# Five groups of unequal size, a pausing gather for the first, and a product ring of its own in a DLRM interaction kernel

**Profiler page.** The page is one execution under the profiler, slowest core; times in us unless marked ns, Lnnn a source line. Parts: engine busy times, 40 slices in busy tenths (PEclk is TensorE's granted clock), DMA queues, the critical chain, the costliest instruction groups (busy, mean ns, idle before and its releaser), DMA issues.

```text
span 1356.7 us, 17588 instructions
## 1 busy us (share of the span) xinstructions
PE 1306.8 (96%) x7024; PEld 461.3 (34%) x7024; DVE 931.0 (69%) x803; ACT 83.4 (6%) x137; POOL 604.4 (45%) x646
## 2 busy tenths in 40 slices
PE   1699999999999999999999999999999999999999
PEld 0233333333333333333333333333333333333333
DVE  0367778877635877788744678777864577788870
ACT  0000000000000000000000000000000000000001
POOL 6777772554424455555432455555542345510000
PEclk9799999999999999999999999999999999999999
DMA  4222231222212222222211222222221122211100
GB/s 160 47 65 66 66 78 56 58 65 69 54 29 54 56 58 60 74 57 61 74 33 30 54 77 57 57 78 58 57 57 50 30 56 77 58 46 59 40 1 0
DMA packets 33463, 77.40 MB, mean 57 GB/s; under 512 B 12068, under 2 KB 12580, under 8 KB 33256
## 3 DMA queue, kind: packets, MB, share of 16 engines
q1 hardware_dynamic: 12768, 55.13, 13.2%
q0 software_dynamic: 20480, 21.01, 8.0%
q10 hardware_dynamic: 136, 0.14, 0.0%
HBM read 76.22 MB, written 0.01 MB: 56 GB/s over the span
## 4 chain that ended last, share of the span: by engine, by line
PE 89%; issue 4%; POOL 3%; DVE 3%; DMA 0%; ACT 0%; DVEq 0%
PE Ups L321 50%; PE Zps L331 27%; PE Ups L342 7%; POOL stage L221 3%; DVE P L280 3%; PE Ups L349 2%; PE Ups L308 2%; PE Ups L355 1%; DMA idx<-ids 0%; DMA stage<-tbl,idx 0%; ACT V L234 0%; DVEq L186 0%; ACT ys L259 0%
## 5 line engine op out<-in xcount | busy, mean ns | idle before, releaser
L280 DVE TENSOR_TENSOR P<-Ups,V 128x1024 f32<-128x1024 f32 x800 | 930.8, 1218 | 388.1 <-PE Ups L321 384.5
L221 POOL DMA_INDIRECT stage<-tbl,idx x640 | 603.8, 943 | 591.4 <-DVE P L280 458.1
L321 PE MATMUL Ups<-V,wf 64*128 64x512 f32 x3200 | 768.3, 612 | 11.1 <-ACT V L234 6.1
L321 PEld LDWEIGHTS Ups<-V,wf 64*128 64x128 f32 x3200 | 288.4, 187 | 443.4 <-DVE P L280 221.8
L331 PE MATMUL Zps<-P,sel 128*32 128x512 f32 x3200 | 384.6, 598 | 0.0
L331 PEld LDWEIGHTS Zps<-P,sel 128*32 128x32 f32 x3200 | 83.6, 109 | 269.4 <-issue 146.4
L342 PE MATMUL Ups<-z,w1s 128*128 128x512 f32 x224 | 99.6, 598 | 0.0
L234 ACT COPY V<-Ups 128x512 f32<-128x512 f32 x80 | 46.9, 586 | 765.4 <-PE Ups L308 765.4
L308 PE MATMUL Ups<-ident,stage 128*128 128x128 f32 x320 | 54.6, 295 | 36.6 <-DMA stage<-tbl,idx 36.6
L308 PEld LDWEIGHTS Ups<-ident,stage 128*128 128x128 f32 x320 | 35.0, 145 | 98.2 <-DVE P L280 50.1
L342 PEld LDWEIGHTS Ups<-z,w1s 128*128 128x128 f32 x224 | 41.5, 190 | 58.3 <-issue 48.2
(11 more groups left out here) (7 smaller groups left out, 0.8 us busy)
## 6 DMA issues: line engine op xcount, KB each, us to landing
wf<-w_units SPq DMA_DIRECT2D x80, 640.0 KB, 4.0
stage<-tbl,idx POOLq DMA_INDIRECT x640, 2.5
w1s<-w SPq DMA_DIRECT2D x1, 1792.0 KB, 11.1
w2s<-w SPq DMA_DIRECT2D x1, 512.0 KB, 12.1
idx<-ids SPq DMA_DIRECT2D x1, 320.0 KB, 3.0
z<-dense_t ACTq DMA_DIRECT2D x4, 32.0 KB, 1.8
y<-ys ACTq DMA_DIRECT2D x4, 2.0 KB
w3s<-w SPq DMA_DIRECT2D x1, 1.0 KB, 11.7
```

Of the source, the lines that this page charges most:

```text
L221: pool.indirect_dma_start(out=stage[:, m % STAGE_SLOTS, t, D * f:D * f + D], out_offset=None, in_=tables[field][:, :], in_offset=bass.Indi ...
L280: dve.tensor_tensor(P[:, n % P_SLOTS, :, :], Ups[:, slot, :, :], v, ALU.mult).then_inc(mul_done, 1)
L321: last = pe.matmul(Ups[:, slot, b, :], wf[rows, c % W_SLOTS, u * W_COLS:(u + 1) * W_COLS], V[rows, g % 2, pair, :], start=True, stop=True)
```

**Old kernel.**

| what | value |
|---|---|
| time, median of 3 runs | 1358.81 us (1358.69 to 1358.99) |
| the profiled execution's own time | 1358.74 us |
| its span in the profile | 1356.7 us |
| TensorE (PE) busy | 1306.8 us, 96% |
| VectorE (DVE) busy | 931.0 us, 69%, 1218 ns for one product |
| GpSimd (POOL) busy | 604.4 us, 45%, 943 ns for one gather |
| ScalarE (ACT) busy | 83.4 us, 6% |
| TensorE busy in 0 to 34 us, 34 to 68 us, 68 to 102 us | 5.99, 21.60, 31.70 us |
| granted clock in these three stretches | 1.00, 0.76, 0.94 |

**Task.**

```python
e = jnp.stack([tbl_f[ids[:, f]] for f in range(40)], axis=1)   # 2048 x 40 x 64
vi, vj = e[:, i_idx, :], e[:, j_idx, :]                        # 780 pairs of fields
viW = jnp.einsum('bpd,pde->bpe', vi, W)                        # W: 780 x 64 x 64
z = jnp.einsum('bpe,bpe->bp', viW, vj)                         # 2048 x 780
h = jnp.concatenate([z, dense_ctx], axis=1)                    # 2048 x 796
h = jnp.maximum(h @ W_top1 + b_top1, 0.0)                      # 796 x 512
h = jnp.maximum(h @ W_top2 + b_top2, 0.0)                      # 512 x 256
y = h @ W_top3                                                 # 256 x 1
```

**Modification.** The groups get 256, 384, 512, 512 and 384 rows, and instructions work on that many columns. Within the first group GpSimd waits, before it issues the gathers of a pair, until all gathers of the pair before have landed. The two PSUM banks of `Zps` become one bank `Zps` and one bank `Tps`; transposes and network layers write to `Tps` (the last group's first six layer steps write to `Ups` instead), and the three `Ups` slots hold units alone. `STAGE_SLOTS` falls from 6 to 5, and the positions of gathers and transposes come from a table of points (gather number, unit). The diff, cut to its core:

```diff
-GROUPS = 4
-GB = B // GROUPS
-TILES = GB // P128
+SIZES = (256, 384, 512, 512, 384)
+GROUPS = len(SIZES)
+GB = max(SIZES)
...
-U_SLOTS, P_SLOTS, STAGE_SLOTS = 3, 12, 6
-BATCH = 4
-PACE = 6.4
-RAMP_UNITS, UNITS_PER_PAIR, PAIR_LEAD = 112, 10, 18
+U_SLOTS, P_SLOTS, STAGE_SLOTS = 3, 12, 5
+BATCH, LAG = 4, 4
+LAND_UNITS = 4
+def gathers(m):
+    return 2 * SIZES[m // PAIRS] // P128
+PACE = ((2 * PAIRS * SIZES[0] // P128, 134), (113, 200), (200, 322), (256, 400), (360, 530), (PAIRS * B // 64, 880))
+def gather_after(m, i):
+    at = sum(gathers(x) for x in range(m)) + i
+    for (g0, u0), (g1, u1) in zip(PACE, PACE[1:]):
+        if g0 <= at < g1:
+            return u0 + (at - g0) * (u1 - u0) // (g1 - g0)
+    return 0
+def boundary(n):
+    return n + (BATCH - 1 - n) % BATCH + 0.5
 def tr_at(m):
     g, r = divmod(m, PAIRS)
+    first = g * NU + START[PAIRS - 1 - r]
     if g == 0:
-        first = START[PAIRS - 1 - r]
-        return first - 0.5 + 0.01 * r if r < 9 else min(first - 4.5, PACE * m - 16)
-    return RAMP_UNITS + UNITS_PER_PAIR * (m - PAIRS) + PAIR_LEAD + 0.3
+        return first - 0.5 + 0.01 * r if r < 14 else min(first - 4.5, 102 + 8.5 * (r - 14))
+    return min(boundary(gather_after(m, gathers(m) - 1) + LAND_UNITS), first - 1.5) + 0.0001 * r
...
         Ups = ctx.enter_context(nc.psum_tensor("Ups", [P128, U_SLOTS, 2, GB], fp32))
-        Zps = ctx.enter_context(nc.psum_tensor("Zps", [P128, 2, GB], fp32))
+        Tps = ctx.enter_context(nc.psum_tensor("Tps", [P128, GB], fp32))
+        Zps = ctx.enter_context(nc.psum_tensor("Zps", [P128, GB], fp32))
...
+        def mlp_bank(g, x):
+            return Ups[:, x // 2, x % 2, :SIZES[g]] if g == GROUPS - 1 and x < 6 else Tps[:, :SIZES[g]]
...
                 wait(pool, tr_done, m - STAGE_SLOTS + 1)
-                for t in range(TILES):
+                if 0 < m < PAIRS:
+                    pool.wait_ge(gathered[(m - 1) % STAGE_SLOTS], 16 * gathered_count(m - 1))
+                for t in range(SIZES[g] // P128):
...
-                dve.tensor_tensor(P[:, n % P_SLOTS, :, :], Ups[:, slot, :, :], v, ALU.mult).then_inc(mul_done, 1)
+                dve.tensor_tensor(P[:, n % P_SLOTS, :, :rows], Ups[:, n % U_SLOTS, :, :rows], v, ALU.mult
+                                  ).then_inc(mul_done, 1)
...
-                        last = pe.transpose(Ups[:, slot, 0, P128 * t:P128 * (t + 1)], stage[:, m % STAGE_SLOTS, t, :],
+                        last = pe.transpose(Tps[:, P128 * t:P128 * (t + 1)], stage[:, m % STAGE_SLOTS, t, :],
                                             ident[:, :])
...
+                    wait(pe, mul_done, n - U_SLOTS + 1)
...
-                        last = pe.matmul(Ups[:, slot, b, :], wf[rows, c % W_SLOTS, u * W_COLS:(u + 1) * W_COLS],
-                                         V[rows, g % 2, pair, :], start=True, stop=True)
+                        last = pe.matmul(Ups[:, n % U_SLOTS, b, :size], wf[rows, c % W_SLOTS, u * W_COLS:(u + 1) * W_COLS],
+                                         V[rows, g % 2, pair, :size], start=True, stop=True)
...
-                        wait(pe, z_done, g * ZT + tile - 1)
+                        wait(pe, z_done, g * ZT + tile)
```

More of the change, by code:

```diff
@@ L8 @@
 P128 = 128
-GROUPS = 4
-GB = B // GROUPS
-TILES = GB // P128
+SIZES = (256, 384, 512, 512, 384)
+GROUPS = len(SIZES)
+GB = max(SIZES)
+FIRST_ROW = [sum(SIZES[:_g]) for _g in range(GROUPS)]
 PAIRS = F // 2
@@ L67, in z_slot, with gathered_count @@
     return ZT if t == 0 and g % 2 else t
-U_SLOTS, P_SLOTS, STAGE_SLOTS = 3, 12, 6
-BATCH = 4
-PACE = 6.4
-RAMP_UNITS, UNITS_PER_PAIR, PAIR_LEAD = 112, 10, 18
+U_SLOTS, P_SLOTS, STAGE_SLOTS = 3, 12, 5
+BATCH, LAG = 4, 4
 MLP_STEPS = N1 // P128 + N2 // P128 + 1
 TOTAL = GROUPS * NU
+LAND_UNITS = 4
+def gathers(m):
+    return 2 * SIZES[m // PAIRS] // P128
+def gathered_count(m):
+    return sum(gathers(x) for x in range(m % STAGE_SLOTS, m + 1, STAGE_SLOTS))
+PACE = ((2 * PAIRS * SIZES[0] // P128, 134), (113, 200), (200, 322), (256, 400), (360, 530), (PAIRS * B // 64, 880))
[7 more added lines that the diff above has]
+    return n + (BATCH - 1 - n) % BATCH + 0.5
 def tr_at(m):
     g, r = divmod(m, PAIRS)
+    first = g * NU + START[PAIRS - 1 - r]
     if g == 0:
-        first = START[PAIRS - 1 - r]
-        return first - 0.5 + 0.01 * r if r < 9 else min(first - 4.5, PACE * m - 16)
-    return RAMP_UNITS + UNITS_PER_PAIR * (m - PAIRS) + PAIR_LEAD + 0.3
[L88 to L93, removed]
+        return first - 0.5 + 0.01 * r if r < 14 else min(first - 4.5, 102 + 8.5 * (r - 14))
+    return min(boundary(gather_after(m, gathers(m) - 1) + LAND_UNITS), first - 1.5) + 0.0001 * r
 def red_at(q):
-    batch = 2 * q // BATCH
-    return min((batch + 2) * BATCH - 0.5 + 0.0001 * (q % BATCH), TOTAL - 0.4 + 0.0001 * q)
+    last = 2 * q + 1
+    return min(boundary(last + LAG), TOTAL - 0.4) + 0.01 + 0.00001 * q
 def mlp_at(g, m):
     at = red_at((g + 1) * QUADS - 1)
-    if g == GROUPS - 1:
-        return at + 0.01 * (m + 1)
-    return at + (m + 1) * BATCH + 0.1 + (BATCH if m >= 4 else 0) + (BATCH if m == 6 else 0)
+    return at + 0.01 * (m + 1) if g == GROUPS - 1 else int(at) + (m + (m >= 4) + (m == 6)) * BATCH + 0.6
 def pe_order():
@@ L118 @@
 PE_STEPS = pe_order()
-U_USES = [s for s in PE_STEPS if s[0] != "red"]
-U_AT = {s: k for k, s in enumerate(U_USES)}
+T_USES = [s for s in PE_STEPS if s[0] in ("tr", "mlp") and s[:2] != ("mlp", GROUPS - 1)]
+T_AT = {s: k for k, s in enumerate(T_USES)}
 def act_order():
-    steps = [(tr_at(m) + 0.001, ("v", *divmod(m, PAIRS))) for m in range(GROUPS * PAIRS)]
-    steps += [(red_at(g * QUADS + tile_end(t) - 1) + 0.001, ("z", g, t)) for g in range(GROUPS) for t in range(ZT)]
-    steps += [(mlp_at(g, m) + 0.001, ("mlp", g, m)) for g in range(GROUPS) for m in range(MLP_STEPS)]
+    steps = [(tr_at(m) + 0.000001, ("v", *divmod(m, PAIRS))) for m in range(GROUPS * PAIRS)]
+    steps += [(red_at(g * QUADS + tile_end(t) - 1) + 0.000001, ("z", g, t)) for g in range(GROUPS) for t in range(ZT)]
+    steps += [(mlp_at(g, m) + 0.000001, ("mlp", g, m)) for g in range(GROUPS) for m in range(MLP_STEPS)]
     return [s for _, s in sorted(steps, key=lambda x: x[0])]
@@ L154, in build @@
         ys = sb("ys", [P128, GB])
-        stage = sb("stage", [P128, STAGE_SLOTS, TILES, P128])
-        idx = sb("idx", [P128, GROUPS * TILES, F], i32)
+        stage = sb("stage", [P128, STAGE_SLOTS, GB // P128, P128])
+        idx = sb("idx", [P128, B // P128, F], i32)
         ident = sb("ident", [P128, P128])
@@ L222, in _ @@
                             out=stage[:, m % STAGE_SLOTS, t, D * f:D * f + D], out_offset=None, in_=tables[field][:, :],
-                            in_offset=bass.IndirectOffsetOnAxis(ap=idx[:, g * TILES + t, field:field + 1], axis=0),
+                            in_offset=bass.IndirectOffsetOnAxis(ap=idx[:, FIRST_ROW[g] // P128 + t, field:field + 1], axis=0),
                         ).then_inc(gathered[m % STAGE_SLOTS], 16)
@@ L228, in _ @@
             for kind, g, x in act_order():
+                rows = SIZES[g]
                 if kind == "v":
                     m = g * PAIRS + x
-                    slot = U_AT[("tr", g, x)] % U_SLOTS
                     act.wait_ge(tr_done, m + 1)
                     wait(act, mul_done, (g - 1) * NU)
-                    act.copy(V[:, g % 2, PAIRS - 1 - x, :], Ups[:, slot, 0, :]).then_inc(v_done, 1)
+                    act.copy(V[:, g % 2, PAIRS - 1 - x, :rows], Tps[:, :rows]).then_inc(v_done, 1)
                 elif kind == "z":
@@ L240, in _ @@
                         act.wait_ge(mlp_done, (g - 2) * MLP_STEPS + 4)
-                    act.copy(z[:, z_slot(g, x), :], Zps[:, (g * ZT + x) % 2, :]).then_inc(z_done, 1)
+                    act.copy(z[:, z_slot(g, x), :rows], Zps[:, :rows]).then_inc(z_done, 1)
                     if x == 0:
                         act.wait_ge(z_done, g * ZT + 1)
-                        act.dma_start(z[DENSE_ROW:DENSE_ROW + DENSE, z_slot(g, 0), :],
-                                      dense_t[:, g * GB:(g + 1) * GB]).then_inc(dense_loaded, 16)
+                        act.dma_start(z[DENSE_ROW:DENSE_ROW + DENSE, z_slot(g, 0), :rows],
+                                      dense_t[:, FIRST_ROW[g]:FIRST_ROW[g] + rows]).then_inc(dense_loaded, 16)
                 else:
-                    slot = U_AT[("mlp", g, x)] % U_SLOTS
+                    out = mlp_bank(g, x)
                     if g == 0 and x == 0:
@@ L251, in _ @@
                     if x < 4:
-                        act.activation(h1[:, x, :], Ups[:, slot, 0, :], ACT.Relu, bias=b1s[:, x:x + 1]
+                        act.activation(h1[:, x, :rows], out, ACT.Relu, bias=b1s[:, x:x + 1]
                                        ).then_inc(mlp_out, 1)
                     elif x < 6:
-                        act.activation(h2[:, x - 4, :], Ups[:, slot, 0, :], ACT.Relu, bias=b2s[:, x - 4:x - 3]
```

(45 more changed lines are left out.)

**Effect.** Change in run time: +0.78%.

The changed kernel takes 1369.29 us (median of 8 runs, 1368.6 to 1370.83) against 1358.78 us before: a ratio of 1.0078, 95% interval 1.0067 to 1.0089. It is about 10.5 us slower.

A forecast was written before the change was run, and what follows sets the result against it. TensorE was taken to set the time almost everywhere. From 1358.8 us, minus 24 for product waits, plus 19 for batches and layers, minus 3 at the start, plus 4 for late gathers: about 1355 us, range 1342 to 1367.

The forecast's parts named there:

- Fewer waits with separate product slots: TensorE's steady work: transposes hold one of three slots; the separate bank removes 0.64 us per five batches, about 24 us.
- 50 more batches: TensorE, same columns in more batches: some 0.36 us of a batch does not shrink with the rows, 18 us more.
- 1 us in the layers: Network layers on TensorE: 1 us more, beside the 18 us for the additional batches.
- its way to the slow side: Small batches keep more fixed cost than estimated, pause costs its full length: about 1366 us; slower by over 0.2%, chance 0.35.
- The start: First group's arrivals: a pair takes about 7.7 us, work overtakes near 80 us, loss 50 instead of 53: gains 3 us.
- The pause: GpSimd's wait between pairs in the first group: gives back nearly all that the small group saves.
- Late gathers in the second group: Second group: the table releases gathers late for the seventh to tenth pair, an estimated 4 us of waits.

**Why the prediction was wrong.**

The main cause of the measured outcome is that 250 batches of four units replace 200. TensorE pays for each a part that does not shrink with the rows, so the same columns take 33.5 us more: 3.13, 4.25 and 5.48 us a batch at 256, 384 and 512 rows. With five groups of 512 and four times 384 rows, and neither a pause nor a smaller first group, the kernel took 1372.8 us where four groups of 512 took 1342.3. The gain of the separate bank and of the transposes' new places could not pay for that, and the pause took about half of what the small first group gave.

Built up part by part, in the runs' times:

| step | us | difference |
|---|---|---|
| before | 1358.9 | |
| product slots without guests, transposes between units and reductions, groups of 512 | 1342.3 | -16.6 |
| with the five unequal groups and their table of gathers | 1356.1 | +13.8 |
| with the pause (the change) | 1369.3 | +13.2 |

The 13.8 us hold the 33.5 us of batches, some 3 of transposes and 1.8 of waits for gathers in the second group, less an estimated 25 that a first group of 256 rows saves at the start while nothing pauses (TensorE's loss by 140 us, counted as below: 56 us in groups of 512, 32 here).

- **Fewer waits with separate product slots, forecast at 24 us: too large, and the cause misread.** The forecast saw that five batches and two transposes took 0.64 us too long, and put all of it down to waits for a product, because a transpose holds a slot. The stretch did fall from 29.24 to 28.62 us (forecast 28.60). But about 0.4 us of it was that a transpose stood between the units of a batch, which then took 3.83 us instead of 3.63; the changed code moves the transposes between units and reductions. By the trace the places are worth an estimated 13 us and the product waits 7. With groups of 512 and no pause, the two together gained 16.6 us; later transposes in the first group added 3.8 us of waits for copies, which the forecast had left out.
- **50 more batches, forecast at 18 us, and 1 us in the layers: the step that failed.** The mechanism was right, the size was not. The forecast took 0.36 us a batch as the part that does not shrink, read at 512 rows, for the new batches, and let the narrow ones keep no more. That part is 0.41 us at 384 rows (100 batches) and 0.57 at 256 (50 batches). So the term is 33.5 us, 15 more than forecast, and with it alone the sum would have come to 1370. That this is so near the measured 1369.3 is luck: the slots gained 7 us less than forecast and the start about 7 more, and the two cancel. The forecast named such a growth as its way to the slow side, and priced it at 1366.
- **Why narrow batches keep more.** At 256 rows the fourth unit of a batch finds no free slot, since the product of the first (684 ns at 512 elements) isn't done. With products of half the size, and TensorE's work the same, the batch fell from 3.13 to 2.93 us and the kernel from 1369.3 to 1361.7. The forecast's sum held no such wait; it named products no longer hidden at 256 rows only as a way to the slow side. In a burst of four units on three slots the first product decides, not the average of the two engines. At 384 rows no run tested the 0.04 us more, but the trace shows it at the same place: the product of the first unit (950 ns) ends at about 327.12 us in one such batch, and the fourth unit's weights load from 327.18.
- **The part at 512 rows** is paid at the changes between units and reductions: with batches of two units instead of four, 0.35 us stayed beyond the columns of each batch, as 0.36 in a batch of four, and the kernel was 65 us slower with the same matmuls. The Trainium skill says, in "TensorE: Matmul & The Clock Gate", section "The mechanism" (under packing), that weight loads overlap matmuls in flight only where their row groups (the rows of the array that they use) differ. By that rule a change from matmuls on 64 rows to others on 128 would be paid for, as it is. But the trace does not bear the rule out within a kind: weights of reductions, all on the same 128 rows, load at 661.47 and 661.90 us, inside a run of reductions that begins at 661.01. So the rule does not settle why a change costs what it costs, and no run here separates the weight load at a change from the rest of it.
- **The start, forecast to gain 3 us: a row misread.** The forecast took a pair to land 3.75 us after its last gather began. The chain of waits shows a last gather only as the beginning of the DMA piece behind it, and the forecast counted from the gather before that one. The landing is 2.43 us (2.50 before). A paused pair took 6.4 us, later 7.0, not 7.7, and TensorE's last wait for a gather at the start ended at 60.75 us, not near 80. Its waits for gathers at the start fell from 36.6 to 30.4 us (33.7 in all, less 3.3 later). Counted by the units, reductions and transposes begun, at their price in steady work, TensorE had lost about 55 us of the first 140 before and 44 after the change. So the start gained an estimated 10 us, and this error went in the kernel's favour. The lower clock of the start before (0.76 from 34 to 68 us) is not behind it: the kernel before took 1358.78 us both in an execution with a mean granted clock of 0.992 and in one with 0.999.
- **The pause, forecast to give back nearly all that the small first group saves: it gave back about half.** Without the pause the kernel took 1356.1 us, 13.2 less, and TensorE's waits for gathers came to 22.4 us instead of 33.7. Counted as above it lost 32 us at the start without the pause, 44 with it and 55 before. With groups of 512 the pause cost 11.1 us. It takes a landing out of the overlap with the next pair's gathers.
- **Late gathers in the second group, forecast at 4 us: right.** Three waits of 0.95, 0.45 and 1.74 us.

**What to carry to other kernels.**

Before you cut rows into more groups, measure one batch at two widths: if TensorE takes turns between two kinds of matmul, each turn has a price that the width does not change, and it is multiplied by the number of groups. A third kind put in the middle of a run (a transpose between the units of a batch) pays it too, here 0.20 us each, so put it where the kinds change anyhow. A ring that hides a slower engine is to be checked by its first element in a burst (is the first product done when the fourth unit wants its slot?), not by the average of the two engines. In a chain of waits, look where a DMA piece begins before adding it to the instruction that issued it.

**What the runs showed that had not been expected.**

- A change between two kinds of matmul and back costs 0.33 to 0.35 us (65 us for 200 more batches, and 2.91 us for half of the matmuls that took 5.48), as much as three quarters of a reduction of 512 columns done four side by side (0.46 us).
- A wait of TensorE for a slot costs more than the wait: the weight load behind it starts only then. In a batch of 256 rows of the changed kernel the weight loads were idle for 0.33 us until a product was done, and with products of half the size the batch was 0.20 us shorter.
- The first pair's last gather landed 5.84 us after it began, while the first weights were being loaded and the DMA engines were at least eight tenths busy (from 2.5 to 14.5 us); the next landed after 2.31 us. This row of the changed kernel's chain shows it, and what made it slow was not tried:

```profile
7.99 5.84 DMA stage<-tbl,idx
...
17.84 2.31 DMA stage<-tbl,idx
```
